# Three gather stages of a graph network: GpSimd's turns written out, index copies left out, ring places waited for one by one

## The edit

GpSimd's loops over the turns are unrolled in all three stages. Each call names its column of `to_blk` or `fetch_list`, the whole lists, so that ACT makes no copies into `idx_blk` and `fetch_idx`, and the semaphore `fetch_listed` is gone. ACT waits for a ring place's `sent` ahead of that place's copy, where it waited for three places ahead of the first of them. In stage 2 the wait for the fetched tile's write moves from ACT to GpSimd, and the two pairs of fetches move from behind tiles 2 and 3 of the turn to behind tiles 3 and 4.

```diff
             def scatter_blocks(layer):
                 def scatter_block(i, r):
                     pool.wait_ge(staged, i * SPAN[layer] + (GATHERED[layer] + RING + r + 1))
                     pool.sem_inc(issued, 1)
+                    t = i * RING + r
                     pool.indirect_dma_start(
-                        gbuf, bass.IndirectOffsetOnAxis(idx_blk[:, r:r + 1], 0), node_rows[:, r, :], None,
+                        gbuf, bass.IndirectOffsetOnAxis(to_blk[:, t:t + 1], 0), node_rows[:, r, :], None,
                         bounds_check=NBLK - 1, oob_is_err=False).then_inc(sent[r], 16)
                 def fetch_messages(i, k):
-                    if k == 0:
-                        pool.wait_ge(fetch_listed, i + 1)
-                        pool.sem_inc(issued, 1)
                     pool.indirect_dma_start(
                         fetched_rows[:, k, 0:D], None, msg_rows,
-                        bass.IndirectOffsetOnAxis(fetch_idx[:, k:k + 1], 0)).then_inc(fetched, 16)
+                        bass.IndirectOffsetOnAxis(fetch_list[:, i, k:k + 1], 0)).then_inc(fetched, 16)
...
-                    def mixed_turn(i):
+                    for i in range(RR):
                         for r in range(WIDE):
                             scatter_block(i, r)
-                            if r == 0 and not first_of(i):
+                            if r == 0 and i > 0:
                                 scatter_fetched(i - 1)
-                            if r in (2, 3):
+                            if r == WIDE - 2 and i > 0:
+                                pool.wait_ge(fetched_sent, 16 * i)
+                                pool.sem_inc(issued, 1)
+                            if r >= WIDE - 2:
                                 for k in range(2):
-                                    fetch_messages(i, 2 * (r - 2) + k)
-                    mixed_turn(0)
-                    with pool.Fori(1, RR) as i:
-                        mixed_turn(i)
+                                    fetch_messages(i, 2 * (r - WIDE + 2) + k)
                     scatter_fetched(RR - 1)
                 else:
-                    with pool.Fori(0, RR) as i:
+                    for i in range(RR):
                         for r in range(RING):
                             scatter_block(i, r)
...
                         act.wait_ge(gathered, i * wide + (RING + base + r + 1))
-                        if r % IDX == 0:
-                            n = min(IDX, wide - r)
-                            for k in range(r, r + n):
-                                if layer > 1 or not first_of(i):
-                                    act.wait_ge(sent[k], i * 16 + 16 * sends_before(layer, k))
-                            act.copy(idx_blk[:, r:r + n], to_blk[:, bass.ds(at, n)])
+                        if layer > 1 or not first_of(i):
+                            act.wait_ge(sent[r], i * 16 + 16 * sends_before(layer, r))
+                            act.sem_inc(issued, 1)
...
-                        if layer == 2 and r == 2:
-                            if not first_of(i):
-                                act.wait_ge(fetched_sent, i * 16)
-                            act.copy(fetch_idx[:, :], fetch_list[:, bass.ds(i, 1), :].rearrange(
-                                "p a k -> p (a k)")).then_inc(fetch_listed, 1)
```

More of the change, by code:

```diff
@@ L87 @@
 LANE_SETS = RING // 2
-IDX = 3
 PAY = 8
@@ L267, in gnn_kernel @@
         fetch_g = B[:, 5 * COLS:5 * COLS + RR * BLK].rearrange("p (i k) -> p i k", k=BLK)
-        fetch_idx = sb("fetch_idx", [P, BLK + 1], U32)
         first_b = sb("first_b", [GROUPS, 2, GROUPS])
@@ L289, in gnn_kernel @@
         to_blk = sb("to_blk", [P, TILES], U32)
-        idx_blk = sb("idx_blk", [P, RING], U32)
         lanes = sb("lanes", [P, TILES * BLK], BF16)
@@ L354, in gnn_kernel @@
         own_part, own_added = sem("own_part"), sem("own_added")
-        msgs_out, fetch_listed, fetched, fetched_sent = (sem(s) for s in (
-            "msgs_out", "fetch_listed", "fetched", "fetched_sent"))
+        msgs_out, fetched, fetched_sent = (sem(s) for s in ("msgs_out", "fetched", "fetched_sent"))
         turned_lanes, lane_rows_made, lane_rows_out = (sem(s) for s in (
@@ L687, in scatter_block @@
                     pool.sem_inc(issued, 1)
+                    t = i * RING + r
                     pool.indirect_dma_start(
-                        gbuf, bass.IndirectOffsetOnAxis(idx_blk[:, r:r + 1], 0), node_rows[:, r, :], None,
+                        gbuf, bass.IndirectOffsetOnAxis(to_blk[:, t:t + 1], 0), node_rows[:, r, :], None,
                         bounds_check=NBLK - 1, oob_is_err=False).then_inc(sent[r], 16)
                 def fetch_messages(i, k):
-                    if k == 0:
-                        pool.wait_ge(fetch_listed, i + 1)
-                        pool.sem_inc(issued, 1)
                     pool.indirect_dma_start(
                         fetched_rows[:, k, 0:D], None, msg_rows,
-                        bass.IndirectOffsetOnAxis(fetch_idx[:, k:k + 1], 0)).then_inc(fetched, 16)
+                        bass.IndirectOffsetOnAxis(fetch_list[:, i, k:k + 1], 0)).then_inc(fetched, 16)
                 def scatter_fetched(i):
-                    pool.wait_ge(fetched, i * (16 * BLK) + 16 * BLK)
+                    pool.wait_ge(fetched, 16 * BLK * (i + 1))
                     pool.sem_inc(issued, 1)
                     pool.indirect_dma_start(
-                        gbuf, bass.IndirectOffsetOnAxis(fetch_idx[:, BLK:BLK + 1], 0),
+                        gbuf, bass.IndirectOffsetOnAxis(fetch_list[:, i, BLK:BLK + 1], 0),
                         fetched_rows[:, :, :].rearrange("p k w -> p (k w)"), None,
```

## The computation

```python
aggregated = segment_sum(x[src], dst)                       # layer 1, then / degree
msgs = concat(x[src], x[dst]) @ Wmsg[edge_type]             # layer 2, then segment_sum by dst / count
out  = segment_sum((x @ W)[row] * norm, col)                # layer 3, norm = dinv[row]*w*dinv[col]
```

## Baseline

| | us |
|---|---|
| median of 3 runs | 4157.21 |
| profiled execution | 4159.72, span 4157.6 |
| POOL busy, share of the span | 1916.0, 46% |
| PE busy | 2994.1, 72% |
| ACT busy | 1096.4, 26% |
| source stage 1, window | 1549 to 1932 |
| source stage 2, window | 2368 to 3017 |
| source stage 3, window | 3419 to 3819 |

### One profiled run, no edit

How to read it: one execution, slowest core, us unless ns; L and a number is a source line. 1 busy time by engine, 2 the same in 40 slices (tenths; PEclk the granted TensorE clock), 3 DMA queues, 4 the chain that set the end, 5 groups by cost and what they waited for, 6 DMA issues and landing times.

```text
span 4157.6 us, 90899 instructions
## 1 busy us (share of the span) xinstructions
PE 2994.1 (72%) x22101; PEld 2609.1 (63%) x22102; DVE 2487.1 (60%) x6634; ACT 1096.4 (26%) x3584; POOL 1916.0 (46%) x1876
## 2 busy tenths in 40 slices
PE   8455444444288867776887799999799957766996
PEld 7233222222277747666887599998778856666885
DVE  7666666666477783333777544444367773333887
ACT  0111000000011154443222232222232047778003
POOL 3777777777600126664000177776743016664000
PEclk9999999999999988998999999999999979998998
DMA  6444444444377617775774454444367716675884
GB/s 191 144 142 147 140 147 141 145 147 140 117 244 230 201 40 238 236 238 181 233 234 148 132 157 151 154 152 153 109 207 226 248 40 231 231 232 187 263 266 123
DMA packets 499449, 736.60 MB, mean 177 GB/s; under 512 B 79317, under 2 KB 308702, under 8 KB 498382
## 3 DMA queue, kind: packets, MB, share of 16 engines
q1 hardware_dynamic: 404958, 498.38, 40.5%
q0 software_dynamic: 94448, 237.72, 15.6%
HBM read 486.89 MB, written 294.76 MB: 188 GB/s over the span
## 4 chain that ended last, share of the span: by engine, by line
POOL 23%; PE 21%; issue 19%; DMA 17%; DVE 8%; ACT 4%; DVEq 3%; SPq 2%; POOLq 1%; ACTq 1%
POOL slots L642 18%; PE ps L1218 10%; DMA gbuf<-ring_raw,idx_blk 10%; POOL gbuf L688 3%; PE ps L1244 3%; DMA ring_raw<-gbuf 2%; ACT ring_raw L846 2%; DMA ring_raw<-slots 2%; DVEq L428 2%; DVE hot_raw L1644 2%; PE ps L1097 2%; DMA ring_raw<-msg_rows,fetch_idx 1%; POOL ring_raw L696 1%; DVE hot_raw L1636 1%; PE ps L1255 1%
## 5 line engine op out<-in xcount | busy, mean ns | idle before, releaser
L1218 PE MATMUL ps<-ring_raw,hot_raw 128*128 128x128 f32 (+2 forms) x8256 | 1030.7, 282 | 186.5 <-DVE hot_raw L1636 131.0
L688 POOL DMA_INDIRECT gbuf<-ring_raw,idx_blk x731 | 744.0, 1018 | 900.7 <-DMA msg_rows<-big 429.0
L1218 PEld LDWEIGHTS ps<-ring_raw,hot_raw 128*128 128x128 f32 x8256 | 972.2, 193 | 256.3 <-DVE hot_raw L1636 105.3
L642 POOL DMA_INDIRECT slots<-ring_raw,idx_edges x782 | 763.3, 976 | 241.0 <-issue 241.0
L1244 PE MATMUL ps<-big,hot_raw 128*128 x5160 | 593.0, 277 | 38.5 <-ACT ring_raw L849 34.7
L1244 PEld LDWEIGHTS ps<-big,hot_raw 128*128 128x128 f32 x5160 | 584.1, 193 | 47.8 <-issue 47.0
L1132 PE MATMUL ps<-big 128*49 128x343 bf16 (+6 forms) x784 | 263.5, 489 | 403.5 <-DVE big L1532 402.1
L1132 PEld LDWEIGHTS ps<-big 128*49 128x49 bf16 x784 | 114.0, 159 | 546.0 <-DVE big L1532 312.0
L1654 DVE TENSOR_TENSOR big<-big,ps 128x128 f32 (+2 forms) x1032 | 294.3, 285 | 269.3 <-PE ps L1218 229.2
L1636 DVE SCALAR_TENSOR_TENSOR hot_raw<-ring_raw,back,lane_ids 128x512 f32<-128x512 f32 x516 | 386.1, 748 | 90.3 <-DMA ring_raw<-gbuf 41.5
L1255 PE MATMUL ps<-big,hot_raw 128*128 x2064 | 285.9, 298 | 130.4 <-ACT ring_raw L846 105.0
(11 more groups left out here) (262 smaller groups left out, 3513.0 us busy)
## 6 DMA issues: line engine op xcount, KB each, us to landing
ring_raw<-gbuf SPq DMA_DIRECT2D x774, 268.0 KB
ring_raw<-slots SPq DMA_DIRECT2D x258, 272.0 KB
ring_raw<-in_edge_attr SPq DMA_DIRECT2D x111, 448.0 KB, 4.0
zr<-lane_rows SPq DMA_DIRECT2D x387, 128.0 KB
zt<-lane_rows SPq DMA_DIRECT2D x344, 128.0 KB
pays_raw<-key_rows SPq DMA_DIRECT2D x112, 224.0 KB
big<-src_rows SPq DMA_DIRECT2D x112, 112.0 KB
slots<-ring_raw,idx_edges POOLq DMA_INDIRECT x782
```

Of the source, the lines that this page charges most:

```text
L642: pool.indirect_dma_start(edges, bass.IndirectOffsetOnAxis(idx_edges[0:n, u, j:j + 1], 0), edge_rows[0:n, u, j, :], None).then_inc(scatter ...
L688: pool.indirect_dma_start(gbuf, bass.IndirectOffsetOnAxis(idx_blk[:, r:r + 1], 0), node_rows[:, r, :], None, bounds_check=NBLK - 1, oob_is ...
L1218: ins = pe.matmul(bank(r % 3, width), hots[:, r, j * P:(j + 1) * P], rows[:, j, 0:width], start=j == 0, stop=j == BLK - 1)
```

## Measured

Change in run time: -2.6%.

The kernel takes 4046.86 us, median of 8 runs (4039.15 to 4052.43), against 4156.66 us for the kernel before in the same rounds: a ratio of 0.9737, 95% interval 0.9726 to 0.9747, or 110 us less. The profiled execution has a span of 4040.3 us, against 4157.6 us.

The account below looks back on a forecast made before the run. GpSimd was taken to pace stages 1 and 3, with PE busy 593.2 of 649 us in stage 2. Gains of 46 + 57 + 20 = 123 us from 4157 gave about 4035 us, range 4000 to 4090 us.

Parts of the forecast that it names:

- The sum: Whole kernel: 46 us from stage 1, 57 from stage 3 and 20 from stage 2 make 123 us less, about 4035 us.
- bubbles: Stages 1 and 3: GpSimd's waits less 0.30 us a call, 54 us in stage 1 and 67 us in stage 3.
- 85%: Stages 1 and 3: share of the bubbles taken back by waiting for each place alone, 46 + 57 us.
- six calls: Stages 1 and 3: a place's own cycle is under 7 us, against six calls of 1.3 us, 7.9 us.
- The step that failed: stage 2: Stage 2: 42 us of fetch-list waiting goes, a new wait comes, net gain 20 us.
- The new wait: Stage 2: fetched write about 2.7 us after the last fetch, which lands after 2.6 to 4.1; up to 1.4 us, 43 turns.
- TensorE's 593.2 us of work: Stage 2: PE is busy 593.2 of 649 us and idles 36 us in all.
- Code loading: GpSimd's turns written out in the three stages: loading the code costs a few us.
- the way to the other side: GpSimd's straight-line code: 3.1 us instruction stops at every twentieth of some 950 calls, 150 us, about 4185 us; slower 0.05.
- that reading of the row: GpSimd, once after the loop: a 3.1 us stop was taken as waiting for instructions.

## Review

### Why the prediction was right, and where one term was not

- **The sum.** 123 us less were forecast, to 4035 us; 110 us less were measured, 4046.86 us, inside the range of 4000 to 4090 us. Stage 1 gave 51 us where 46 were forecast, stage 3 gave the 57 us forecast, and stage 2 gave 2 us where 20 were forecast.

- **The main cause: ScalarE waited for three ring places before it copied one tile.** In stages 1 and 3 GpSimd sets the pace, with a call of 0.97 us and a gap of 0.30 us, but ScalarE handed it tiles three at a time, after the last of three writes had landed. The prediction read 54 and 67 us of bubbles (waiting beyond 0.30 us a call) out of GpSimd's waits and took back 85%, 103 us, a share that it chose without a reason; some 91% went. The two stages became 51.4 and 57.0 us shorter, 108.4 us, and 5 and 6 us of bubbles are left. That the wait is the cause is shown both ways: with the three-place wait put back alone in these stages the kernel took 4139.83 us, against 4147.5 us for the kernel before, and with only the wait taken apart in the old kernel, loops kept and more index copies made, it took 4042.49 us.

- **Why it pays to wait for one place.** In the chain that ended last, the old kernel has 3.8 to 5.6 us, nearly always, from the start of a write to its landing, for a call that the profile shows as 0.97 us; three of them in stage 1:

```profile
1599.02 4.82 DMA gbuf<-ring_raw,idx_blk
...
1608.27 4.58 DMA gbuf<-ring_raw,idx_blk
...
1617.26 4.17 DMA gbuf<-ring_raw,idx_blk
```

With the copy that is under 7 us for a place, and six calls take 6 x 1.3 = 7.8 us (the prediction wrote 7.9): a place is nearly always free before GpSimd comes round to it, provided that it isn't held for its neighbours. The Trainium skill, in "Perfetto Trace Analysis", section "DMA Instruction — SWDGE (GPSIMD)", says that the profile's end of such a call is when the last descriptor is written and not when the data has moved; the trace agrees, 0.97 us against those 3.8 us and more.

- **The step that failed: stage 2.** The prediction took off 42 us for the fetch list that GpSimd no longer waits for, saw that the fetched write now follows the last fetch by a single call, and still kept a net gain of 20 us. The stage went from 646.4 to 644.4 us. The new wait was priced too low: its bound of 1.4 us a turn is 60 us in 43 turns, and a net gain of 20 us leaves 22 us for it, without a reason. It came in 38 of 43 turns, 60.1 us, or 60.1 - 38 x 0.30 = 49 us above the usual gap, which cancels the 42 us. The wait that was taken off was also misread. ScalarE copied the list late because it waited, in 42 of 43 turns, for the fetched tile's last write to land, and that landing still has to come before the next fetch. With the copies gone and the fetches back in their old place, GpSimd waited 43.9 us for that landing itself. ScalarE's copy in the trace of the old kernel, with its waiting and what ended it:

```profile
L857 ACT COPY fetch_idx<-tables 128x5 uint32 (+1 forms) x43 | 8.5, 197 | 399.2 <-DMA gbuf<-ring_raw,fetch_idx 399.2
```

In the timeline after the change the last fetch starts at 2609.58, one tile's call stands between, and the write waits 2.17 us:

```profile
2609.58 1.16 POOL L691 DMA_INDIRECT ring_raw<-msg_rows,tables  x1 [0.30 <-issue]
2611.04 1.01 POOL L686 DMA_INDIRECT gbuf<-ring_raw,to_blk  x1 [0.30 <-issue]
2614.22 1.09 POOL L698 DMA_INDIRECT gbuf<-ring_raw,tables  x1 [2.17 <-DMA ring_raw<-msg_rows,tables]
```

- **What held stage 2.** The fetched tile has one buffer, so that a turn's fetches wait for the last turn's write to land, and the write for the fetches. With the fetches one tile earlier the 60.1 us of waiting for the fetch became 43.9 us of waiting for the write, and the stage took 635.2 us. With two buffers, and the write three calls behind the last fetch, both waits went and the stage took 596.4 us; the kernel ran at 0.961 of the time before the change, against 0.9737. How much of that the later write gives by itself was not measured. The prediction named TensorE's 593.2 us of work as what would limit stage 2; that floor is real, and with two buffers the chain that ended last is 97% TensorE's products there, but the ring through one buffer held the stage 48 us above it.

- **Code loading, and the way to the other side.** The prediction allowed a few us for loading the longer code, and feared that straight-line code would make GpSimd stop 3.1 us for instructions now and then. With the turns written out alone the kernel took 4147.0 us against 4147.5 us: nothing. The 3.13 us that it took for code loaded behind the loop is there too in the trace of that run, where there is no loop to leave:

```profile
2994.43 3.98 DMA ring_raw<-msg_rows,fetch_idx
...
2998.54 3.13 issue
```

So that reading of the row was wrong. The 3.13 us stand there in every kernel, looped or written out, in which the call before the last write of stage 2 is the write of a tile; where it is a fetch, as in the kernel after the change, 0.59 us stand there. What GpSimd does in those 3.13 us stays open.

- **The index copies.** That ScalarE no longer copies indices is worth little: without the copies, but with the three-place wait, stages 1 and 3 took 380.4 and 393.1 us in one trace, against 385.6 and 397.6 us in one with both, some 5 us each.

### What to carry to other kernels

Wait for each place of a buffer ring alone: here a wait for three places of six, which saved small copies, turned a steady stream into bursts, and the bursts showed as idle time of the engine that the ring feeds. The copies themselves were cheap here, and so were the loops; count the bubbles of the pace setter, gaps above the usual gap, to know what such a wait costs. Before a wait is moved, ask how many buffers the data has: around a single buffer the waits form a ring, and moving a call mostly moved the wait; a second buffer, with the write three calls behind the fetch, removed it.

### What the runs showed that was not expected

- Writing out about 950 calls of GpSimd, with waits against constants in place of registers, changed nothing that can be measured (ratio 1.0004, 0.9995 to 1.0014).
- Three times as many index copies on ScalarE, 121.5 us in place of 50.0 us, cost next to nothing either: with the copies the stages took 340.2 and 343.4 us, without them 338.6 and 341.8 us.
- A place's write still landed in time, for the most part, when the stage moved 260 GB/s in place of 231 GB/s: ScalarE's waits for a landed write in stage 1 came to 22.7 us in 28, where they had been 192.4 us in 74.
